# Seven-product layers: partial sums that run on in PSUM, and the kept rows fetched later

## The edit

From the second matrix on, the products P1, P2, P3 and P6 of one matrix are accumulated one after another in one bank, the chain bank, without a new start. ScalarE copies the running sum out after P1 (p1), P2 (u2) and P3 (u3); after P6 it is C21 itself. P4 and S4's product share bank 2 (P4 is copied out as p7, its sum with S4's product and u2 is C12), and P5 has bank 3. VectorE adds C11, C22 and C12 only. The order of the seven becomes 0, 3, 1, 4, 2, 6, 5, where the numbers index QUADS. In the first matrix of a layer P1 has bank 0 and P2 and P3 run on in bank 1, and VectorE makes u2 and u3 there as before. The feature halves of a pair change places (C11 and C12 come out first), so the order of the transposes, of the last stores and of the first chunks of the layer behind follows. The kept rows of x are fetched once the first pair has been turned. The diff, cut:

```diff
         QUADS = ("A11", "S2", "S3", "S1", "A12", "A22", "S4")
-        QUAD_BANK = (0, 1, 3, 2, 0, 3, 2)
-        FIRST_ORDER = (0, 4, 6, 1, 2, 3, 5)
-        FIRST_BANK = (0, 1, 3, 2, 4, 3, 5)
+        ORDER = (0, 3, 1, 4, 2, 6, 5)
+        FIRST_ORDER = (0, 4, 6, 1, 3, 2, 5)
+        FIRST_BANK = (0, 1, 1, 2, 4, 3, 5)
         RAW_QUADS = (0, 4, 5)
         POOL_QUADS = (0, 4, 6)
-        DVE_QUADS = (1, 2, 3, 5)
+        DVE_QUADS = (1, 3, 2, 5)
+        BLOCKS = ("C11", "C22", "C12", "C21")
...
+        c22, p_u = [work[:, n * HT:(n + 1) * HT] for n in range(2)]
...
+        def chain_bank(q):
+            return q % 2
+
+        def block_bank(q, c):
+            if q == 0:
+                return {"C11": 4, "C12": 5, "C21": 3}[c]
+            return {"C11": 3, "C12": 2, "C21": chain_bank(q)}[c]
...
-        LAST_STORES = ((7, 3, NT, 7), (8, 0, 2, 3), (9, 0, 3, 7), (10, 2, NT, 3))
+        LAST_STORES = ((7, 0, 2, 3), (8, 3, NT, 7), (9, 2, NT, 3), (10, 0, 3, 7))
...
             pool.wait_ge(t_sum, len(TWO) * HK)
+            pool.wait_ge(x1_saved, 16 * NT)
+            pool.wait_ge(o_rows, 2)
             for m in (HK - 1, KC - 1):
                 pool.dma_start(rows[0:TT, :, m * P:(m + 1) * P], out_tiles[:, :, m * P:(m + 1) * P]
                                ).then_inc(x1_back, 16)
-            pool.wait_ge(x1_saved, 16 * NT)
             pool.wait_ge(o_rows, 4)
...
+                m = p if c in ("C11", "C12") else p + HK
+                if c == "C21" and q:
+                    act.wait_ge(quad_done, L.quads + quads_until(q, 5))
+                else:
+                    act.wait_ge(c_done, L.c + added_until(q, c))
+                if p >= 1:
+                    act.wait_ge(L.gated.prod, blocks_read(q - 1, c))
+                act.activation(silu4[:, BLOCK[c]], block_source(q, c), ACT.Silu,
                                bias=bias[:, L.b_gate, m:m + 1]).then_inc(L.gated.silu, 1)
 
-            def quads(L, after_first, after_highs, after_all):
+            def save_part(L, q, name):
+                to, t, last_reader = {"p1": (p1, 0, "C22" if q == 1 else "C11"), "p7": (p7[:, 0:HL], 3, "C22"),
+                                      "u2": (u2, 1, "C12"), "u3": (u3, 2, "C21" if q == 1 else "C22")}[name]
+                bank = 2 if name == "p7" else chain_bank(q)
+                act.wait_ge(quad_done, L.quads + quads_until(q, t))
+                if q >= 1:
+                    act.wait_ge(c_done, L.c + added_until(q - 1, last_reader))
+                act.activation(to, acc[:, bank, 0:to.shape[-1]], ACT.Copy).then_inc(part_saved, 1)
+
+            def quads(L, pair_out, near_rows, far_rows, ending):
...
-                    more = q + 1 < KC
-                    if more and q != 1:
-                        quad_high(L, q + 1, 0)
-                    act.wait_ge(quad_done, L.quads + quads_until(q, 0))
-                    if q >= 1:
-                        act.wait_ge(c_done, L.c + 3 * q - 1)
-                    act.activation(p1, acc[:, 0, 0:HT], ACT.Copy).then_inc(p1_saved, 1)
-                    if q == 1:
-                        quad_high(L, 2, 0)
-                    after_first(q)
-                    if more:
-                        for t in (1, 2, 3):
-                            quad_high(L, q + 1, t)
-                    after_highs(q)
...
+                    def high(i):
+                        if q + 1 < KC:
+                            quad_high(L, q + 1, ORDER[i])
...
+                    if q == 0:
+                        save_part(L, q, "p1")
+                        high(0)
+                        high(1)
+                        high(2)
+                        save_part(L, q, "p7")
+                        gate("C11")
+                        high(3)
+                        high(4)
+                        gate("C22")
+                        high(5)
+                        gate("C12")
+                        high(6)
+                        gate("C21")
+                        continue
+                    high(0)
+                    save_part(L, q, "p1")
+                    high(1)
                     if is_gate:
-                        if p >= 1:
-                            act.wait_ge(L.gated.prod, 4 * p)
-                        gate_quad(L, C22, 1, p + HK, 3 * q + 1)
-                        gate_quad(L, C11, 0 if q else 4, p, 3 * q + 2)
-                    if more and q >= 1:
-                        for t in (4, 5, 6):
-                            quad_high(L, q + 1, t)
-                    after_all(q)
+                        pair_out(p - 1, 0)
+                    save_part(L, q, "p7")
+                    high(2)
...
+                        pair_out(p - 1, 1)
+                    elif p >= 1:
+                        far_rows(p - 1)
+                    save_part(L, q, "u2")
+                    high(3)
+                    if is_gate:
+                        near_rows(p - 1)
+                    high(4)
+                    save_part(L, q, "u3")
+                    gate("C11")
+                    high(5)
+                    gate("C22")
+                    high(6)
+                    gate("C12")
+                    gate("C21")
...
+            def add_block(L, q, c):
+                if c == "C22":
+                    if q == 0:
+                        dve.wait_ge(part_added, 2 * L.n + 2)
+                        dve.wait_ge(part_saved, L.saved + saved_until(q, "p7"))
+                    else:
+                        dve.wait_ge(part_saved, L.saved + saved_until(q, "u3"))
+                    if q % 2 == 1:
+                        dve.wait_ge(L.gated.silu, blocks_read(q - 1, "C22"))
+                    dve.tensor_tensor(c22[:, 0:HL], p7[:, 0:HL], u3[:, 0:HL], ALU.add).then_inc(c_done, 1)
+                    return
+                t, part, name = {"C11": (4, p1, "p1"), "C12": (6, u2, "u2"), "C21": (5, u3, "u3")}[c]
+                dve.wait_ge(quad_done, L.quads + quads_until(q, t))
+                if q == 0 and c == "C21":
+                    dve.wait_ge(part_added, 2 * L.n + 2)
+                else:
+                    dve.wait_ge(part_saved, L.saved + saved_until(q, name))
+                n = BLOCK[c].stop - BLOCK[c].start
+                o = acc[:, block_bank(q, c), 0:n]
+                dve.tensor_tensor(o, o, part[:, 0:n], ALU.add).then_inc(c_done, 1)
...
+                else:
+                    dve.wait_ge(c_done, L.c + added_until(q, c))
+                dve.wait_ge(L.gated.silu, blocks_read(q - 1, c))
...
+            def first_part(L, t, to):
+                dve.wait_ge(quad_done, L.quads + quads_until(0, t))
+                dve.wait_ge(part_saved, L.saved + 1)
+                dve.tensor_tensor(to, acc[:, FIRST_BANK[t], 0:HT], p1, ALU.add).then_inc(part_added, 1)
+
+            def quad_sums(L, freed, take_out, after_block):
...
-                        n = c.stop - c.start
-                        dve.scalar_tensor_tensor(out=pw[:, c], in0=acc[:, bank, 0:n], scalar=bias[:, L.b_up, m:m + 1],
-                                                 in1=silu4[:, c], op0=ALU.add, op1=ALU.mult).then_inc(L.gated.prod, 1)
-
-                    def second_sum():
-                        dve.wait_ge(p1_saved, L.p1 + q + 1)
-                        dve.wait_ge(quad_done, L.quads + quads_until(q, 1))
-                        dve.tensor_tensor(u2, acc[:, 1, 0:HT], p1, ALU.add).then_inc(u_done, 1)
-
...
-                    def third_sum():
-                        dve.wait_ge(quad_done, L.quads + quads_until(q, 2))
-                        dve.wait_ge(u_done, L.u + 3 * q + 1)
-                        dve.tensor_tensor(u4_u3[:, 1, :], acc[:, 3, 0:HT], u2, ALU.add).then_inc(u_done, 1)
...
+                    def block(c):
+                        add_block(L, q, c)
+                        if not is_gate:
+                            up_block(L, q, c, freed)
+                        if not more:
+                            after_block(c)
...
+                    if more:
                         sums_first(L, q + 1)
...
                     if q == 0:
-                        sums_first(L, 1, third_sum)
-                    elif q == 1:
-                        third_sum()
...
+                        sum_second(L, 1)
+                        low(0)
+                        low(1)
+                        first_part(L, 1, u2)
+                        dve.wait_ge(part_added, 2 * L.n + 1)
+                        dve.wait_ge(part_saved, L.saved + saved_until(0, "p7"))
+                        link(dve.tensor_tensor(p_u[:, 0:HL], acc[:, 2, 0:HL], u2[:, 0:HL], ALU.add))
+                        low(2)
+                        first_part(L, 2, u3)
+                        sum_last(L, 1)
+                        block("C22")
+                        low(3)
+                        dve.wait_ge(quad_done, L.quads + quads_until(0, 6))
+                        o = acc[:, block_bank(0, "C12"), 0:HL]
```

(197 more changed lines are left out.)

136 lines of the change are left out of this document (45 added, 91 removed).

## The program it belongs to

```python
x = x + gnn(layernorm(x), edges, W, b)            # x: 625 x 1024, float32
h = layernorm(x) @ lin0_w + lin0_b
h = silu(h @ swi1_w1 + swi1_b1) * (h @ swi1_w2 + swi1_b2)     # the first seven-product layer
h = moe(h)                                        # 8 experts, top 4, and a shared one
h = h @ lin1_w + lin1_b
h = silu(h @ swi2_w1 + swi2_b1) * (h @ swi2_w2 + swi2_b2)     # the second seven-product layer
return x + h
```

## The kernel as it stood

| what | value |
|---|---|
| median of 3 runs | 1518.08 us |
| the profiled execution, its own time | 1517.28 us |
| its span in the trace | 1515.6 us |
| TensorE matmul busy (PE) | 1503.9 us, 99% |
| VectorE busy (DVE) | 864.1 us, 57% |
| ScalarE busy (ACT) | 606.6 us, 40% |
| granted TensorE clock | 9 tenths or more in all 40 slices, mean 1.0 |
| chain that ended last | PE 93%, DVE 4%, issue 1%, DMA 1%, ACT 1% |

### One profiled run, no edit

The page is one execution under the profiler, slowest core; times in us unless marked ns, Lnnn a source line. Parts: engine busy times, 40 slices in busy tenths (PEclk is TensorE's granted clock), DMA queues, the critical chain, the costliest instruction groups (busy, mean ns, idle before and its releaser), DMA issues.

```text
span 1515.6 us, 26954 instructions
## 1 busy us (share of the span) xinstructions
PE 1503.9 (99%) x10372; PEld 1488.6 (98%) x10372; DVE 864.1 (57%) x1408; ACT 606.6 (40%) x918; POOL 142.2 (9%) x150
## 2 busy tenths in 40 slices
PE   9999999999999999999999999999999999999998
PEld 9998999999999999999999999999999999999998
DVE  8664569964533345455555646565654346435886
ACT  6322345542222335353444435454544222224452
POOL 1321010000100100000010100000000233001011
PEclk9999999999999999999999999999999999999999
DMA  4412212553522469777887978788767768221324
GB/s 140 138 43 68 69 45 84 122 152 130 146 84 70 150 177 216 219 192 230 200 245 184 240 217 216 240 208 239 213 200 199 185 145 216 86 77 50 98 78 78
DMA packets 173845, 230.75 MB, mean 152 GB/s; under 512 B 121236, under 2 KB 124986, under 8 KB 173730
## 3 DMA queue, kind: packets, MB, share of 16 engines
q1 hardware_dynamic: 152540, 184.70, 44.6%
q0 software_dynamic: 17952, 35.65, 9.4%
q10 hardware_dynamic: 3238, 8.78, 1.6%
HBM read 183.36 MB, written 18.95 MB: 133 GB/s over the span
## 4 chain that ended last, share of the span: by engine, by line
PE 93%; DVE 4%; issue 1%; DMA 1%; ACT 1%; DVEq 0%; POOL 0%; SPq 0%; ACTq 0%; POOLq 0%
PE acc L1902 88%; PE acc L1882 3%; DVE w_lo L1365 1%; DMA raw<-stream_dram 1%; DVE yrow L1130 1%; DVE yrow L1129 0%; PE acc L2208 0%; PE acc L1867 0%; PE acc L2294 0%; PE acc L1893 0%; DVE work L1424 0%; PE acc L2061 0%; PE acc L1960 0%; PE acc L2234 0%; DVE acc L1411 0%
## 5 line engine op out<-in xcount | busy, mean ns | idle before, releaser
L1902 PE MATMUL acc<-act_x,w_hi 128*128 128x312 f32 (+8 forms) x2304 | 506.9, 309 | 0.6 <-DVE act_b L1378 0.6
L1902 PE MATMUL acc<-act_b,w_hi 128*128 128x312 f32 (+8 forms) x2048 | 450.1, 309 | 0.8 <-DVE work L1424 0.7
L1902 PE MATMUL acc<-act_a,w_hi 128*128 128x314 f32 (+1 forms) x1920 | 422.1, 309 | 1.5 <-issue 1.0
L1902 PEld LDWEIGHTS acc<-act_x,w_hi 128*128 128x128 f32 x2304 | 385.8, 188 | 1.0 <-ACT act_a L913 1.0
L1314 DVE TENSOR_TENSOR w_lo<-raw,w_hi 128x1024 fp32r<-128x1024 f32 x253 | 308.6, 1220 | 105.5 <-ACT w_hi L564 104.4
L1902 PE MATMUL acc<-act_x,w_lo 128*128 128x312 f32 (+8 forms) x1152 | 356.0, 309 | 0.0
L1902 PEld LDWEIGHTS acc<-act_b,w_hi 128*128 128x128 f32 x2048 | 342.4, 189 | 1.7 <-ACT w_hi L885 1.1
L1902 PEld LDWEIGHTS acc<-act_a,w_hi 128*128 128x128 f32 x1920 | 319.9, 190 | 2.9 <-issue 2.4
L1902 PE MATMUL acc<-act_b,w_lo 128*128 128x314 f32 (+8 forms) x1024 | 315.9, 308 | 0.0
L1902 PE MATMUL acc<-act_a,w_lo 128*128 128x314 f32 (+1 forms) x960 | 295.0, 307 | 0.0
L564 ACT ACTIVATE w_hi<-raw 128x1024 fp32r<-128x1024 f32 x264 | 277.0, 1050 | 10.0 <-DMA rows<-yrow 5.5
(11 more groups left out here) (232 smaller groups left out, 1138.0 us busy)
## 6 DMA issues: line engine op xcount, KB each, us to landing
raw<-stream_dram SPq DMA_DIRECT2D x296, 512.0 KB, 4.1
y_dram<-gath POOLq DMA_DIRECT2D x16, 512.0 KB, 4.6
y_dram<-gath POOLq DMA_DIRECT2D x8, 352.0 KB, 6.0
rows<-x_dram ACTq DMA_DIRECT2D x1, 2500.0 KB
out_dram<-rows ACTq DMA_DIRECT2D x5, 500.0 KB
h_rows_dram<-rows ACTq DMA_DIRECT2D x1, 2500.0 KB
rows<-x_dram SPq DMA_DIRECT2D x5, 448.0 KB
out_dram<-rows POOLq DMA_DIRECT2D x2, 560.0 KB, 10.4
```

The lines of the kernel that those rows point to most:

```text
L1902: ins = pe.matmul(o, w, xs_[h], start=(first and w is hi and xs_ is x_hi), stop=(last and w is lo))
```

## Timing with the edit

The edit cost 0.62% of the run time.

The changed kernel takes 1528.12 us, the median of 4 runs (1526.17 to 1529.50), against 1517.86 us of the kernel before in the same comparison (1517.61 to 1518.13). The ratio is 1.0062, with a 95% interval of 1.005 to 1.0075: 10.3 us slower. The profiled execution took 1527.48 us.

What follows compares the result with a forecast made beforehand. TensorE was taken to bound both layers. The end's 0.5 to 0.8 us saving, plus perhaps a 0.7 us wait, less 0 to 1 us of new waits, gave 1517.4 us, range 1515.6 to 1518.9.

Steps and rivals of the forecast that it cites:

- The count of matmuls and their pace at full clock: TensorE in both changed layers: matmul count and width unchanged, 0.145 us each, about 1.74 us a product, 12.2 us a matrix.
- The forecast of 1.8 us a matrix taken from VectorE: VectorE's sums u2, u3 and the 0.82 us double-width addition go, about 1.8 us a matrix net, nearly all off the path.
- The step that failed: In both layers neither VectorE nor ScalarE holds TensorE up; largest single wait for VectorE 0.7 us, once, beside the tail.
- The new waits that were forecast: Copies due before their bank runs on: a few tenths in a matrix where ScalarE comes late, 0 to 1 us in all.
- at worst 4 us over the 14 later matrices: Strongest opposing case: ScalarE's copies 0.3 us late in each later matrix, time 1522 us; slower by over 0.2% given 0.07.
- The end: Behind the last product: 0.50 us addition goes, three transposes (0.33 us) move behind it; net 0.5 to 0.8 us saved.
- The border to the shared expert: Where the layer meets the shared expert: last feature halves come as late as before, within half a microsecond.

## Review

### Why the prediction was wrong

The main cause: at the seam from the first to the second matrix of each layer the change makes TensorE wait for VectorE, which was busy there nearly without a gap before the change (13.90 of 14 us). The largest part is the wait of the first matrix's P3 for VectorE's addition u2, 3.7 us in each layer, with the half clock behind it. The changed kernel took 1528.12 us against 1517.86. Its trace has two waits of 3.7 us, one in each layer, and 2.8 us more behind each at half clock; 7.4 + 5.6 less 2.7 us gained elsewhere in the layers is the 10.3 us.

- The count of matmuls and their pace at full clock, 0.145 us each, held. VectorE's busy time fell by 16.9 us and ScalarE's rose by 17.8, and as forecast nothing of that was on the path in the later matrices: no wait of TensorE is to be seen after the second. The forecast of 1.8 us a matrix taken from VectorE was too high as busy time: 16.9 us over 14 later matrices is 1.2.
- The step that failed: that neither VectorE nor ScalarE holds TensorE up, since no wait for VectorE over 0.7 us was seen before. The absence of waits was read as slack, and new waits were counted for ScalarE's copies alone; the wait for VectorE's addition u2 = P1 + P2 in the first matrix was put at nothing. It measured 3.7 us in each layer. Before the change VectorE was busy for 13.90 of 14 us there (232 to 246 us, in the first layer). TensorE did not feel it because P3 started anew in another bank than P2, at 232.27 us, without waiting for u2 (233.55). The change lets P3 run on in P2's bank, once VectorE has made u2 from it, and it moves u2 in VectorE's order from ahead of the weight sums to behind three of them, C11 and two low halves. P2 was done at 232.2 us, u2 at 237.36, P3 started at 237.57.
- How much of the loss is that one wait, the runs show by taking it away. With u2 and u3 earlier in VectorE's order, u2 as early as before the change, the wait and the half clock behind it were gone and the time was 1521.21 us, 6.9 us less; with P3 in a bank of its own it was 1522.96 us, 5.2 less. So taking that wait away gives back half to two thirds of the 10.3 us.
- What is left, 3.4 to 5.1 us over the kernel before, is the rest of VectorE's backlog, which reaches TensorE in the second matrix: 2.1 to 2.2 us before P4 and 0.5 us before P2, in each layer. With P3 in its own bank and P4's wait eased as well, P2 waited 2.9 us instead (1525.97 us). With P3 in its own bank, the second matrix's weight sums and low halves cut to 32 of 512 columns, and every other wait left in place, the first layer had no wait but the 0.3 us it had before the change; from inside its first matrix to the router it took 106.2 us, against 106.8 before the change and 112.6 after it. (What followed in that run can't be read, since the cut sums change the routing.) With only the low halves cut, P3 again in its own bank, the time was 1520.61 us and 1.8 us of waiting were left, though VectorE was now busy for 11.43 of 14 us: P4 waited for the silu of C12, behind the silu of C22 in ScalarE's queue, and VectorE made C22 only after a weight sum. There the order of the queues counts beside the load.
- Half clock was no term of the sum. With the 3.7 us filled by 24 matmuls whose result nobody reads, the granted clock stayed at 1.0, and the time was 1523.01 us, 5.1 less than the change, with the work of VectorE and ScalarE the same.
- The new waits that were forecast, 0 to 1 us for ScalarE's copies, or at worst 4 us over the 14 later matrices, were put on the wrong engine and on the wrong matrices. The changed kernel has none of them. The waits for such a copy that were seen in the experiments, 0.5 us and in one run 2.9, fell on the second matrix alone, where the copy stood behind a silu that waited for VectorE.
- The end was sized well: 0.5 to 0.8 us saved were forecast; the last product ends 0.3 us nearer to the end of the span, and three transposes of 0.33 us now lie behind it and no longer ahead. The border to the shared expert, forecast within half a microsecond, lost its 0.2 us wait.

What stays open: a kernel with a lighter seam in both layers and all sums right wasn't tried, so the gain that is left, 0.6 us in the first layer, was not seen in a whole time, and that VectorE's load explains the rest in the second layer too is argued from the first. The later fetch of the kept rows was not undone alone; no wait names it in any trace.

### What to carry to other kernels

No wait before a change is no sign of slack: look at how busy the other engine is in the very stretch where the new wait will stand, at the start of a stage above all, and at what lies ahead of the wanted instruction in its queue. When products begin to share a bank, the reader of the bank comes onto the path of each of them; give its read a place at the head of its queue, or keep separate banks until its backlog is worked off. Leave that read no later in its queue than it was. If a wait that is taken away comes back at the next product, look for the engine behind all of them.

### What was not expected of the hardware

A wait of TensorE cost more than its length. Behind waits of 3.7 us and 2.9 us, in both layers, the granted clock fell to 0.50, in the second 2.9 us case only some 1 us after the matmuls had resumed. At 0.50, matmuls of 314 columns came every 0.263 us in place of 0.145, and 2.8 us were lost after each 3.7 us wait. Behind 2.2 us in the profiled run it stayed at 1.00; behind 1.8 us it stayed in one layer and fell in the other of the same execution (0.76 and 0.81 in two stretches of 4 us). The spread of times with P3 in its own bank, 1521.06 to 1524.64 us, fits this: the execution at a mean clock of 1.000 was the fastest and one at 0.997 the slowest.

The Trainium skill, "TensorE: Matmul & The Clock Gate", section "What's actually happening", says that the lowered clock is the default state and that activity releases it; the run with the filled wait agrees, with 1.00 in place of 0.50.
